# Statistics of the feed-forward weights inside the attention, quantization in its second half

## What was changed

There are now 128 units: 64 of statistics, then the same 64 of quantization. After the query blocks 0 to 3 of each head VectorE does 1, 2, 2 and 3 of them, so that groups 0 and 1 hold the statistics and groups 2 and 3 the quantization. Both use the two buffers `wqch`; the load of unit v+2 is issued when unit v is done. The totals and the thresholds come between groups 1 and 2. A unit of statistics is one reduction with four results in place of four or eight reductions with one.

```diff
-NWCH = DC + IC
 NWQ = 2 * DC + IC
-WQ_FIRST = 3
-WQ_PER_GROUP = WQ_FIRST + 4 * (NQB - 1)
+WU_AFTER = [1, 2, 2, 3]
...
-    wch = [sbuf(f"wch{i}", [128, I], F32, ph1) for i in range(2)]
...
-        for j in range(NWCH):
-            if j >= 2:
-                e.wait_ge(wstat_red, j - 1)
-            if j < DC:
-                e.dma_start(out=wch[j % 2][:], in_=wupt[j * 128:(j + 1) * 128, :]).then_inc(wstat_ld[j % 2], 16)
-            else:
-                e.dma_start(out=wch[j % 2][:, 0:D],
-                            in_=wdnt[(j - DC) * 128:(j - DC + 1) * 128, :]).then_inc(wstat_ld[j % 2], 16)
-
-        e.wait_ge(th_done, 1)
         e.wait_ge(y1_tr[0], 16 * (NT // 2))
         e.wait_ge(y1_tr[1], 16 * (NT // 2))
         for c in range(DC):
             e.dma_start(out=wo_sp[c * 128:(c + 1) * 128, :],
                         in_=wot[c * 128:(c + 1) * 128, :]).then_inc(wo_cast, 16)
...
-        def wq_load(u):
-            kind, c, hf = wq_unit(u)
-            if u >= 2:
-                e.wait_ge(wq_done, u - 1)
+        def wu_load(v):
+            kind, c, hf = wq_unit(v % NWQ)
+            if v >= 2:
+                e.wait_ge(wu_done, v - 1)
             if kind == "up":
-                e.dma_start(out=wqch[u % 2][:],
-                            in_=wupt[c * 128:(c + 1) * 128, hf * 2048:(hf + 1) * 2048]).then_inc(wq_ld[u % 2], 16)
+                e.dma_start(out=wqch[v % 2][:],
+                            in_=wupt[c * 128:(c + 1) * 128, hf * 2048:(hf + 1) * 2048]).then_inc(wq_ld[v % 2], 16)
             else:
-                e.dma_start(out=wqch[u % 2][:],
-                            in_=wdnt[c * 128:(c + 1) * 128, :]).then_inc(wq_ld[u % 2], 16)
-
-        def wq_store(u):
-            kind, c, hf = wq_unit(u)
-            e.wait_ge(wq_done, u + 1)
-            for j in range(4):
-                dst = tup_sp[hf * 4 + j, c] if kind == "up" else tdn_sp[j, c]
-                e.dma_start(out=dst, in_=tq_bf[:, j * 512:(j + 1) * 512]).then_inc(wq_spilled[u % 2], 16)
+                e.dma_start(out=wqch[v % 2][:],
+                            in_=wdnt[c * 128:(c + 1) * 128, :]).then_inc(wq_ld[v % 2], 16)
+
+        def wu_finish(v):
+            if v >= NWQ:
+                kind, c, hf = wq_unit(v - NWQ)
+                e.wait_ge(wu_done, v + 1)
+                for j in range(4):
+                    dst = tup_sp[hf * 4 + j, c] if kind == "up" else tdn_sp[j, c]
+                    e.dma_start(out=dst, in_=tq_bf[:, j * 512:(j + 1) * 512]).then_inc(wq_spilled[v % 2], 16)
+            if v + 2 < 2 * NWQ:
+                wu_load(v + 2)
...
-            for _ in range(WQ_FIRST):
-                wq_load(u)
-                wq_store(u)
-                u += 1
+            if grp == 0:
+                wu_load(0)
+                wu_load(1)
             for hl in range(4):
                 h = grp * 4 + hl
                 for qb in range(NQB):
...
-                    if qb >= 1:
-                        wq_load(u)
-                        wq_store(u)
+                    for _ in range(WU_AFTER[qb]):
+                        wu_finish(u)
                         u += 1
-        while u < NWQ:
-            wq_load(u)
-            wq_store(u)
-            u += 1
...
-        for j in range(NWCH):
-            e.wait_ge(wstat_ld[j % 2], 16 * (j // 2 + 1))
-            if j < DC:
-                for gi in range(8):
-                    e.tensor_reduce(out=wst_up[:, j * 8 + gi:j * 8 + gi + 1],
-                                    in_=wch[j % 2][:, gi * 512:(gi + 1) * 512],
-                                    axis=AX, op=ALU.add, apply_absolute_value=True)
-            else:
-                c = j - DC
-                for gi in range(4):
-                    e.tensor_reduce(out=wst_dn[:, c * 4 + gi:c * 4 + gi + 1],
-                                    in_=wch[j % 2][:, gi * 512:(gi + 1) * 512],
-                                    axis=AX, op=ALU.add, apply_absolute_value=True)
-            e.drain().then_inc(wstat_red, 1)
...
-        e.tensor_reduce(out=smallA[:, 0:1], in_=wst_up[:], axis=AX, op=ALU.add)
-        e.tensor_reduce(out=smallA[:, 1:2], in_=wst_dn[:], axis=AX, op=ALU.add)
...
-        e.tensor_scalar(out=nth_dn[:], in0=th_dn[:], scalar1=-1.0, scalar2=None, op0=ALU.mult)
-        e.drain().then_inc(th_done, 1)
         e.wait_ge(y1_tr[0], 16 * (NT // 2))
         e.wait_ge(y1_tr[1], 16 * (NT // 2))
...
-        def quant(u):
-            kind = wq_unit(u)[0]
-            th, nth = (th_up, nth_up) if kind == "up" else (th_dn, nth_dn)
-            e.wait_ge(wq_ld[u % 2], 16 * (u // 2 + 1))
-            e.tensor_scalar(out=wq_p[:], in0=wqch[u % 2][:], scalar1=th[:], scalar2=None, op0=ALU.is_ge)
-            e.tensor_scalar(out=wq_n[:], in0=wqch[u % 2][:], scalar1=nth[:], scalar2=None, op0=ALU.is_le)
-            e.drain()
-            if u >= 1:
-                e.wait_ge(wq_spilled[(u - 1) % 2], 64 * ((u - 1) // 2 + 1))
-            e.tensor_tensor(out=tq_bf[:], in0=wq_p[:], in1=wq_n[:], op=ALU.subtract)
-            e.drain().then_inc(wq_done, 1)
+        def totals():
+            e.tensor_reduce(out=smallA[:, 0:1], in_=wst_up[:], axis=AX, op=ALU.add)
+            e.tensor_reduce(out=smallA[:, 1:2], in_=wst_dn[:], axis=AX, op=ALU.add)
...
+            e.tensor_scalar(out=nth_dn[:], in0=th_dn[:], scalar1=-1.0, scalar2=None, op0=ALU.mult)
+            e.drain().then_inc(th_done, 1)
+
+        def wu_unit(v):
+            kind, c, hf = wq_unit(v % NWQ)
+            e.wait_ge(wq_ld[v % 2], 16 * (v // 2 + 1))
+            if v < NWQ:
+                dst = wst_up[:, c * 8 + hf * 4:c * 8 + hf * 4 + 4] if kind == "up" else wst_dn[:, c * 4:c * 4 + 4]
+                e.tensor_reduce(out=dst, in_=wqch[v % 2][:].rearrange("p (g n) -> p g n", n=512),
+                                axis=AX, op=ALU.add, apply_absolute_value=True).then_inc(wu_done, 1)
+            else:
+                th, nth = (th_up, nth_up) if kind == "up" else (th_dn, nth_dn)
+                u = v - NWQ
+                e.tensor_scalar(out=wq_p[:], in0=wqch[v % 2][:], scalar1=th[:], scalar2=None, op0=ALU.is_ge)
+                e.tensor_scalar(out=wq_n[:], in0=wqch[v % 2][:], scalar1=nth[:], scalar2=None, op0=ALU.is_le)
+                e.drain()
+                if u >= 1:
+                    e.wait_ge(wq_spilled[(u - 1) % 2], 64 * ((u - 1) // 2 + 1))
+                e.tensor_tensor(out=tq_bf[:], in0=wq_p[:], in1=wq_n[:], op=ALU.subtract)
+                e.drain().then_inc(wu_done, 1)
...
-            for _ in range(WQ_FIRST):
-                quant(u)
-                u += 1
...
-                    if qb >= 1:
-                        quant(u)
+                    for _ in range(WU_AFTER[qb]):
+                        wu_unit(u)
                         u += 1
-        while u < NWQ:
-            quant(u)
-            u += 1
+            if grp == 1:
+                e.drain()
+                totals()
...
-        e.wait_ge(th_done, 1)
         e.wait_ge(y1_tr[0], 16 * (NT // 2))
         e.wait_ge(y1_tr[1], 16 * (NT // 2))
...
     def tensor_prog(e):
-        e.wait_ge(tot_done, 1)
-        e.matmul(PS[5][0:1, 0:4], ones_f[:, 0:1], smallA[:, 0:4], start=True, stop=True).then_inc(tot_mm, 1)
-        e.wait_ge(tot_row, 1)
-        e.matmul(PS[4][:, 0:4], ones_f[0:1, :], smallA[0:1, 0:4], start=True, stop=True).then_inc(tot_bc, 1)
-        e.wait_ge(th_done, 1)
         e.wait_ge(y1_tr[0], 16 * (NT // 2))
         e.wait_ge(y1_tr[1], 16 * (NT // 2))
...
             if grp >= 1:
                 e.wait_ge(rec_done, hq)
                 e.wait_ge(o_evac, hq)
+                if grp == 2:
+                    e.wait_ge(tot_done, 1)
+                    e.matmul(PS[5][0:1, 0:4], ones_f[:, 0:1], smallA[:, 0:4], start=True, stop=True).then_inc(tot_mm, 1)
+                    e.wait_ge(tot_row, 1)
+                    e.matmul(PS[4][:, 0:4], ones_f[0:1, :], smallA[0:1, 0:4], start=True, stop=True).then_inc(tot_bc, 1)
+                    e.wait_ge(th_done, 1)
                 e.wait_ge(kpre_w, 16 * DC * grp)
```

More of the change, by code:

```diff
@@ L174, in build_core @@
     y1_tr = [sem(f"y1_tr{i}") for i in range(2)]
-    wstat_ld = [sem(f"wstat_ld{i}") for i in range(2)]
-    wstat_red = sem("wstat_red")
     tot_done = sem("tot_done")
@@ L207, in build_core @@
     wq_ld = [sem(f"wq_ld{i}") for i in range(2)]
-    wq_done = sem("wq_done")
+    wu_done = sem("wu_done")
     wq_spilled = [sem(f"wq_spilled{i}") for i in range(2)]
@@ L522, in vector_prog @@
-        e.tensor_scalar(out=s_dnt[:], in0=PS[4][:, 1:2], scalar1=INV_WN, scalar2=EPS,
-                        op0=ALU.mult, op1=ALU.max)
-        e.drain()
[L525 to L528, removed]
-        e.tensor_scalar(out=nth_dn[:], in0=th_dn[:], scalar1=-1.0, scalar2=None, op0=ALU.mult)
@@ L530, in vector_prog @@
-        e.drain().then_inc(th_done, 1)
         e.wait_ge(y1_tr[0], 16 * (NT // 2))
         e.wait_ge(y1_tr[1], 16 * (NT // 2))
-        def quant(u):
-            kind = wq_unit(u)[0]
```

(28 more changed lines are left out.)

## The computation

```python
def _weight_quant(w):
    s = jnp.clip(jnp.mean(jnp.abs(w)), EPS, None)
    return jnp.clip(jnp.round(w / s), -1.0, 1.0) * s      # values -s, 0, s

def _bitlinear(x, w, bits=8):
    return jnp.einsum('bsi,oi->bso', _act_quant(x, bits), _weight_quant(w))

def _ffn(h, w_up, w_down):          # w_up [4096, 2048], w_down [2048, 4096]
    h = jnp.square(jax.nn.relu(_bitlinear(h, w_up)))
    return _bitlinear(h, w_down)

# X [8, 2048, 2048], 16 heads of 128, causal
x = X
x = x + _layernorm(_attn(_layernorm(x)))
x = x + _layernorm(_ffn(_layernorm(x)))
```

## Baseline

| | |
|---|---|
| median of 3 runs (lowest to highest) | 5550.95 us (5530.5 to 5602.55) |
| the profiled execution: time, span of its slowest core | 5531.48 us, 5529.9 us |
| spans of the eight cores | 5453.9 to 5529.9 us |
| busy share: PE, DVE, ACT, POOL | 51%, 34%, 15%, 7% |
| the chain that ended last: PE, DVE, DMA, ACT | 41%, 16%, 14%, 14% |
| mean granted TensorE clock of this core | 0.808 |
| from issue to landing: `wqch<-wdnt`, `tup_sp<-tq_bf` | 5.5 us, 2.2 us |

### One profiled run, no edit

One profiled execution on the slowest core, in us unless ns is written; L12 is line 12 of the kernel. 1 busy time (PEld: TensorE's weight loads), 2 busy tenths in 40 slices (PEclk: granted clock), 3 DMA queues, 4 the chain that ended last, 5 costly groups with the idle time before them and its releaser, 6 DMA issues.

```text
span 5529.9 us, 33206 instructions; the slowest of 8 cores (5453.9 to 5529.9 us)
## 1 busy us (share of the span) xinstructions
PE 2845.8 (51%) x10388; PEld 1087.3 (20%) x10388; DVE 1887.8 (34%) x2752; ACT 824.6 (15%) x929; POOL 379.2 (7%) x715
## 2 busy tenths in 40 slices
PE   0000174555844457555566445268476387377367
PEld 0000031111311112111122111023132133133123
DVE  1136213222132221322212222235663662762662
ACT  1100000222102221022220222200111211210220
POOL 0001110000010001100010100100000000000000
PEclk9999986677867878677787778679788698688688
DMA  5667731111121111211121111321343444434443
GB/s 99 99 183 258 166 46 41 42 41 48 31 65 38 39 47 44 61 42 38 39 52 24 55 48 38 128 111 61 114 118 104 132 122 107 137 107 129 131 113 114
DMA packets 358542, 472.05 MB, mean 85 GB/s; under 512 B 161505, under 2 KB 317153, under 8 KB 337633
## 3 DMA queue, kind: packets, MB, share of 16 engines
q0 software_dynamic: 69088, 251.73, 16.3%
q1 hardware_dynamic: 289282, 218.19, 14.5%
HBM read 385.91 MB, written 83.89 MB: 85 GB/s over the span
## 4 chain that ended last, share of the span: by engine, by line
PE 41%; DVE 16%; DMA 14%; ACT 14%; issue 6%; DVEq 4%; SPq 3%; POOL 1%; ACTq 1%; POOLq 0%
PE psB L1030 7%; ACT pt L836 7%; PE psB L1052 4%; PE psB L920 4%; PE psB L932 4%; PE psB L950 4%; DMA xt<-x 3%; PE psB L982 3%; DMA qfm_ar<-qtile 3%; PE psB L939 2%; PE psB L1009 2%; PE psA L972 2%; PE psA L974 2%; PE psB L986 2%; DMA wch<-wdnt 2%
## 5 line engine op out<-in xcount | busy, mean ns | idle before, releaser
L1030 PE MATMUL psB<-wsl_f,qfm_ar 128*128 128x512 bf16 x2048 | 481.9, 401 | 343.3 <-DMA qfm_ar<-qtile 343.3
L1052 PE MATMUL psB<-wsl_f,qfm_ar 128*128 128x512 bf16 x2048 | 509.6, 416 | 255.0 <-DMA qfm_ar<-qtile 209.8
L836 ACT ACTIVATE pt<-psA,negC 128x1024 bf16<-128x1024 f32 x320 | 356.7, 1115 | 712.5 <-PE psA L974 709.5
L982 PE MATMUL psB<-pt,ones_bf 128*128 128x512 bf16 x320 | 145.6, 455 | 599.0 <-DVEq L611 326.9
L1030 PEld LDWEIGHTS psB<-wsl_f,qfm_ar 128*128 128x128 bf16 x2048 | 208.0, 102 | 617.1 <-issue 400.8
L1052 PEld LDWEIGHTS psB<-wsl_f,qfm_ar 128*128 128x128 bf16 x2048 | 213.3, 105 | 551.3 <-issue 352.7
L900 PE MATMUL psB<-smallA,ones_f 128*1 128x4 f32 x2 | 0.2, 166 | 617.7 <-DVEq L516 617.7
L608 DVE TENSOR_TENSOR pt<-pt,strip 128x512 bf16<-128x512 bf16 x256 | 97.3, 421 | 629.0 <-ACT pt L836 629.0
L950 PE MATMUL psB<-y_fm,wsl 128*128 128x512 bf16 x1024 | 283.1, 439 | 5.6 <-DVEq L575 5.6
L957 PE MATMUL psB<-sq_t,ones_f 128*128 128x512 f32 x128 | 92.7, 815 | 348.9 <-DVE sq_t L590 348.9
L1009 PE MATMUL psB<-wo_bf,y_fm 128*128 128x512 bf16 x1024 | 237.4, 393 | 53.5 <-DVE at_f L640 46.4
(11 more groups left out here) (158 smaller groups left out, 3399.2 us busy)
## 6 DMA issues: line engine op xcount, KB each, us to landing
wsl_f<-tup_sp SPq DMA_DIRECT2D x512, 128.0 KB, 2.8
wsl_f<-tdn_sp SPq DMA_DIRECT2D x512, 128.0 KB, 2.8
wch<-wupt POOLq DMA_DIRECT2D x16, 2048.0 KB, 8.9
wch<-wdnt POOLq DMA_DIRECT2D x32, 1024.0 KB, 5.5
wqch<-wupt POOLq DMA_DIRECT2D x32, 1024.0 KB, 5.7
wqch<-wdnt POOLq DMA_DIRECT2D x32, 1024.0 KB, 5.5
xt<-x SPq DMA_DIRECT2D x16, 1024.0 KB, 12.1
tup_sp<-tq_bf POOLq DMA_DIRECT2D x128, 128.0 KB, 2.2
```

What stands on the lines that cost most here:

```text
L836: e.activation(out=p_t[sb][:], in_=S2[sb], func=ACT.Exp, bias=negC[:], scale=1.0).then_inc(exp_done, 1)
L982: e.matmul(PS[5], ones_bf[:, :], p_t[sb][:, 0:512], start=(u == 0), stop=False)
L1030: mm = e.matmul(PS[4 + m % 4], q1fm[:, c * 512 + t * 128:c * 512 + (t + 1) * 128], wsl_f[:, (j % 3) * SLOT + c * 512:(j % 3) * SLOT + (c + ...
L1052: mm = e.matmul(PS[4 + m % 4], q2fm[:, c * 512 + t * 128:c * 512 + (t + 1) * 128], wsl_f[:, s * SLOT + (c % 16) * 512:s * SLOT + (c % 16 + ...
```

## Measured

The kernel now needs 6.9% less time.

| | before | after |
|---|---|---|
| median | 5576.75 us (4 runs) | 5166.63 us (4 runs) |
| the profiled execution: time, span of its slowest core | 5531.48 us, 5529.9 us | 5172.45 us, 5170.9 us |
| mean span of the eight cores, same executions | 5492.5 us | 5120.4 us |
| busy share: PE, DVE, ACT, POOL | 51%, 34%, 15%, 7% | 55%, 36%, 16%, 8% |
| ratio of the times | | 0.9311 (95% interval 0.9237 to 0.9385) |

A forecast was written before the change was run, and what follows sets the result against it. It took the kernel to wait on the statistics loop ahead of the projections and on VectorE's softmax chain shared with quantization; 275 + 104 + 45 - 45 - 16 = 363 us, 5551 to about 5190 us, 8 in 10 between 5130 and 5265.

The forecast's parts named there:

- The main cause: Ahead of the projections: the statistics loop, in which TensorE does nothing, leaves; only the last transpose stays, about 275 us saved.
- the end of a head: Groups 0 and 1, after a head's last query block: three reductions with one late load take about one quantization's 11.8 us.
- The head of each group: Before the first query eviction: three quantizations go, the query product keeps about 6 us; 26 us saved per group, 104 in all.
- The price in groups 2 and 3: At head ends three quantizations through one output buffer take 19.5 us, 7.5 us more at six heads: 45 us lost.
- The prediction's way to no change: Groups 2 and 3: load and store in series (13.4 us) delay masks and evictions some 355 us, near 5500 us; same 0.04.
- the masks: In the attention, other than at head ends: the quantizations fit ahead of the masks, which were ready 14.5 us after an eviction.
- The totals between groups 1 and 2: Before group 2 of the attention: the totals add about 16 us.
- the tail after the last head: After the last head: four leftover quantizations (13.4 us each) go, the last head ends with three, not one; about 45 us saved.

## Review

### Why the prediction was right

The prediction was 5190 us, between 5130 and 5265; measured were 5166.63 us, a ratio of 0.9311 (0.9237 to 0.9385). It took 363 us off a median of 5550.95 us; the mean span of the eight cores fell by 372.1 us.

**The main cause.** TensorE waited 274.6 us less for its first projection (mean of eight cores: 648.0 to 373.4 us), because the statistics of the feed-forward weights no longer stand ahead of it; the prediction had 275. TensorE's longest wait (us in total, times, longest), before for the statistics' totals, after for the K weights, each on the slowest core:

```profile
PE psB L900 <- DVEq L516: 617.7, 1, 617.7
...
PE psB L892 <- DMA wsl<-wkt: 396.6, 1, 396.6
```

With the statistics loop put back ahead, and the quantization left in groups 2 and 3, the kernel took 0.969 of the time before and the projection began at 651.1 us. The mean span was then 205.8 us longer than that of the changed kernel: this is what moving the statistics is worth net, after what they cost inside the attention. The other 166 us of the 372 come with the statistics still ahead, from loads issued earlier and from the new places of the quantization.

**Why a loop of 290 us could be moved and cost so little.** The prediction held that the reductions fit into time in which VectorE waited anyway, but for the end of a head, where three reductions would hold up the next head's query eviction about as long as one quantization had before. The heads themselves did not grow (1782.5 to 1771.1 us). Only the end of each head shows the reductions: there a free gap is 2.0 us (measured with no units in groups 0 and 1), and three reductions with one late load leave about 10.4 us. That is less than the 12 us that one quantization with an exposed load took there before, so the prediction was 10 us too cautious over six gaps.

**The head of each group.** The prediction took 26 us for each of four groups, the time of three quantizations less the query product they hid; measured were 26.3. It read an exposed load of 5.7 us in each of the three; but the first had its load in time, and the second and third waited 8.5 and 8.4 us for theirs. With only the loads moved ahead, and the three units left in place, the 33.7 us there fell to 22.2: most of the waits for loads went, and waits for the output buffer (2.9 and 1.7 us) took part of their place. The rest, down to the 7 us that the product needs, was the place itself.

**The price in groups 2 and 3.** Three quantizations at the end of a head were put at 19.5 us, 45 us more over six gaps; they took 21.1 us where read, and the gaps grew by 53.4 us. This is the one cost that came out larger than forecast, by 8 us. Its mechanism was right: the second and the third wait until the stores of the one before have left the single output buffer (2.9 and 1.9 us), and the third also for its load (1.6 us); the other 14.6 us are nearly all VectorE's work. VectorE runs its instructions in order, so the query eviction behind them starts 0.26 us after the last of them ends. That agrees with what the Trainium skill says (TensorE: Matmul & The Clock Gate, section "Architectural detail: the array is 16× 32×32, not 1× 128×128"): it calls the queues of ScalarE and VectorE strictly first in, first out. Moving one unit from the end of each head to the place after its third query block shortened the twelve gaps by 83.6 us, and the heads did not grow.

**What did not come.** The prediction's way to no change was that every quantization in groups 2 and 3 would pay load and store in series, 13.4 us each, 40 us for three. It did not, because the load of the unit two places on is issued as soon as its buffer is free: three took 21.1 us. Nor did the masks wait for long: in the tightest place, after the second query block, two units held the next mask up by at most 0.5 us. The Trainium skill (DMA: Bandwidth & Descriptors, section "Anatomy of one DMA — SWDGE (gpsimd) path") gives about 2.0 us plus the bytes at 436 GB/s; by it, as an estimate, a 1 MB load takes 4.4 us and a 128 KB store 2.3 us. The page of the profile after has 5.7 to 5.9 us and 2.2 us, so the store agrees and the load is longer.

**The small terms, and luck.** The totals between groups 1 and 2 cost 13.0 us (predicted 16), and the tail after the last head fell by 47.0 us (predicted 45). The heads were 11.4 us shorter and the stages around them 9.1 us longer, neither forecast; no run isolates these, and on single cores they vary by as much. About 4 of the 9.1 us come from two cores whose first projections ran at a lower clock. That the misses of single terms, up to 11 us either way, add up to only 9 us of 372 is in part luck.

### What to carry to other kernels

A pass over weights that only a later stage needs can leave the front of the kernel and give back most of what it cost there (here 206 of 278 us), if its work is cut into units that fit the waits of an engine in a later stage; count the slots, the places between other work at which units can stand, one by one. Here only the slot behind which a critical instruction stands in the same queue lengthened the stages. In that slot the price is not the engine's work alone but the chain of load, work and store through its buffers (21.1 us for three units, 6.4 of them waits), so put the fewest units there, and issue loads as soon as a buffer is free. Before crediting a move with the whole gain, undo it alone: here 206 of 372 us were the move, the rest came from loads and places that needed no move.

### What the runs showed of the hardware

The slowest core of the profiled run gained less (359 us) than the mean (372 us). Its first K and V projections took 68.9 and 69.0 us at a mean granted clock of 0.84 and 0.79, between the levels of 1.2 and 2.4 GHz, where those of its second group took 57.7 and 57.3 us (0.96 in the K projection). Of its die, cores 0 and 1 show a longer stage from the first K projection to the last norm (212.9 and 224.1 us), cores 2 and 3 do not (200.9 and 200.3 us). In the run with 1, 2, 3 and 2 units it is cores 2 and 3 (213.2 and 221.3 us), and in the profiled run of the kernel before no core (199.6 to 202.0 us). It is not tied to the first group: with the statistics ahead and one unit after each query block, cores 0 and 1 had K or V projections of 61 to 70 us in each of the first three groups. What brings the lower clock was not tried.

One reduction of 128 x 2048 to four results per partition took 2.28 us in the mean, four reductions of 128 x 512 in a row 2.46 us from the start of the first to the end of the last (their records, 0.68 us each, overlap): 0.06 us less for each instruction that is left out.
